# A graph network kernel: own features of 40 of 99 edge steps gathered ahead and loaded back, and 19 sets of edge statistics taken one step earlier

### What is the reference?

```python
def gcn_layer(x, W, b, src, dst, num_nodes):
    deg = segment_sum(ones, dst, num_nodes)
    dinv = where(deg > 0, rsqrt(deg), 0.0)
    norm = dinv[src] * dinv[dst]
    msg = (x @ W)[src] * norm[:, None]
    return segment_sum(msg, dst, num_nodes) + b

# gnn: three gcn_layers with self loops added to (src, dst)
h = maximum(layernorm(x), 0.0)
x = x + gnn(h, edge_index, W1, b1, W2, b2, W3, b3)
h = maximum(layernorm(x), 0.0)
X = h @ zeros((256, 256)).at[src, dst].set(edge_weight)   # only edges with both ends below 256 have a place in it
return x + X
```

### What does the change do?

`EARLY` holds the 40 steps e of the first pass with e mod 5 equal to 0 or 3. Their own rows are gathered in the lead-in, through eight places in the slots of `xe`, and SyncE stores them to `own_x` (`lay_down`). In the first pass such a step gathers only its sources; SyncE loads its own rows back from `own_x` right after the load of the dense tile's features (`load_early`), and ScalarE no longer stores them. On VectorE the statistics of the step behind a lone tile (e mod 5 equal to 0, so always an early one) are taken in the lone tile's step, ahead of the wait for the square root (`edge_stats`). Semaphores are shared to make room.

```diff
--- before.py
+++ after.py
@@ -50,6 +50,8 @@
 GAP = 4
 LATE = 7
 DEEP = 15
+EARLY = [e for e in range(STEPS) if 2 * e % 5 < 2]
+DEPTH = 8
 BIG = float(1 << 20)
 MAGIC = 1.5 * (1 << 23)
 assert HT % RING == 0 and TILES * PER >= E and DENSE % SLOTS == 0
@@ -204,11 +206,14 @@
         own_ld = sems("own_ld", SLOTS)
         plain_st = sems("plain_st", SLOTS)
         ox_st = sems("ox_st", SLOTS)
+        early_st = sems("early_st", DEPTH)
+        back_ld = sems("back_ld", SLOTS)
         v_st = [None, sems("v1_st", SLOTS), sems("v2_st", SLOTS)]
         xe_ld = sems("xe_ld", SLOTS)
         tg_ld = sems("tg_ld", SLOTS)
         v_ld = sems("v_ld", SLOTS)
-        deep_ld = sems("deep_ld", DEEP)
+        deep_ld = sems("deep_ld", max(DEEP - 2 * SLOTS, DEPTH))
+        early_ld = deep_ld[0:DEPTH]
         xd_ld = sems("xd_ld", SLOTS)
         out_sc = sems("out_sc", SLOTS)
 
@@ -374,14 +379,33 @@
         def gather_done(e):
             if edge_pass(e) < 3:
                 return v_ld[e % SLOTS], 32 * uses(STEPS, e)
-            j = e - 2 * STEPS
-            return deep_ld[j % DEEP], 32 * (j // DEEP + 1)
+            j = (e - 2 * STEPS) % DEEP
+            p, turn = j % SLOTS, 32 * ((e - 2 * STEPS) // DEEP + 1)
+            if j < SLOTS:
+                return v_ld[p], 32 * all_uses(2, p) + turn
+            if j < 2 * SLOTS:
+                return tg_ld[p], 32 * all_uses(1, p) + turn
+            j -= 2 * SLOTS
+            return deep_ld[j], 32 * len(range(j, len(EARLY), DEPTH)) * (j < DEPTH) + turn
 
         def uses(first, e):
             return len(range(e, first - 1, -SLOTS))
 
         def all_uses(k, p):
             return sum(e % SLOTS == p for e in range((k - 1) * STEPS, k * STEPS))
+
+        def early_slot(i):
+            s = i % DEPTH
+            return xe[:, s % SLOTS, 2 * (s // SLOTS):2 * (s // SLOTS) + 2, :]
+
+        def fetched(e):
+            return sum(32 if b in EARLY else 64 for b in range(e, -1, -SLOTS))
+
+        def kept(e):
+            return 16 * sum(b not in EARLY for b in range(e, -1, -SLOTS))
+
+        def brought_back(e):
+            return 16 * sum(b in EARLY for b in range(e, -1, -SLOTS))
 
         def edge_rows(e):
             return slice(2 * P * (e % STEPS), 2 * P * (e % STEPS + 1))
@@ -417,20 +441,41 @@
                 sp.dma_start(out[ROWS * d:ROWS * (d + 1), :].rearrange("(p j) d -> p j d", j=4), osb[:, d % SLOTS, :, :])\
                     .then_inc(o_st[d % SLOTS], 16)
 
+            def lay_down(first, last):
+                for i in range(first, min(last, len(EARLY))):
+                    sp.wait_ge(early_ld[i % DEPTH], 32 * (i // DEPTH + 1))
+                    sp.dma_start(own_x[edge_rows(EARLY[i]), :].rearrange("(p u) r -> p u r", p=P), early_slot(i))\
+                        .then_inc(early_st[i % DEPTH], 16)
+
+            def load_early(e):
+                if e in EARLY:
+                    if e == 0:
+                        for s in range(DEPTH):
+                            sp.wait_ge(early_st[s], 16 * len(range(s, len(EARLY), DEPTH)))
+                    sp.wait_ge(norm_done, e + 1)
+                    wait_past(sp, ox_st[e % SLOTS], kept(e - SLOTS))
+                    sp.dma_start(xe[:, e % SLOTS, 2:4, :], own_x[edge_rows(e), :].rearrange("(p u) r -> p u r", p=P))\
+                        .then_inc(back_ld[e % SLOTS], 16)
+
             for d in range(4):
                 load(d)
+            lay_down(0, 9)
             sp.wait_ge(ranks_ready, 1)
             sp.dma_start(rank_rows.rearrange("a (h t m) -> t (a h) m", h=2, m=P), ranks8[:, :, :]).then_inc(ranks_st, 16)
             sp.wait_ge(ranks_st, 16)
             sp.dma_start(keys[:, :], rank_rows.broadcast_to([P, TILES * P])).then_inc(keys_ld, 16)
             for d in range(4, LEAD):
+                lay_down(9 + 4 * (d - 4), 9 + 4 * (d - 3))
                 load(d)
                 store(d - 4)
+            lay_down(9 + 4 * (LEAD - 4), len(EARLY))
 
 
             sp.wait_ge(s_tab, 1)
             sp.dma_start(node_table.rearrange("(p l) k -> p (l k)", p=P), tab[:, :, :, :].rearrange("p s j k -> p (s j k)"))\
                 .then_inc(s_table, 16)
+            for e in range(SLOTS):
+                load_early(e)
 
             def load_own(e, k):
                 p = e % SLOTS
@@ -444,7 +489,7 @@
                 p = e % SLOTS
 
                 for q in range(SLOTS):
-                    sp.wait_ge(ox_st[q], 16 * all_uses(1, q))
+                    sp.wait_ge(ox_st[q], kept(STEPS - 1 - (STEPS - 1 - q) % SLOTS))
                 sp.wait_ge(fin_ready, e % STEPS + 1)
                 sp.dma_start(xe[:, p, 2:4, :], own_x[edge_rows(e), :].rearrange("(p u) r -> p u r", p=P))\
                     .then_inc(xd_ld[p], 16)
@@ -465,6 +510,8 @@
 
                 if is_dense(d):
                     load(d)
+                if edge_pass(es[0]) == 1 and es[0] >= SLOTS:
+                    load_early(es[0])
                 if edge_pass(es[4]) in (1, 2):
                     store_edges(es[4], edge_pass(es[4]))
                 if is_dense(back(d, 4)):
@@ -569,8 +616,15 @@
                            gather_done(e)[0])
 
             def gather_x(e):
-                for j in range(4):
+                for j in range(2 if e in EARLY else 4):
                     gather(xe[:, e % SLOTS, j, :], x, idx_ends_sb[:, e, j:j + 1], xe_ld[e % SLOTS])
+
+            for i, e in enumerate(EARLY):
+                wait_past(pool, early_st[i % DEPTH], 16 * (i // DEPTH))
+                for j in range(2):
+                    gather(early_slot(i)[:, j, :], x, idx_ends_sb[:, e, 2 + j:3 + j], early_ld[i % DEPTH])
+            for s in range(DEPTH):
+                pool.wait_ge(early_st[s], 16 * len(range(s, len(EARLY), DEPTH)))
 
             def step(es, d, c):
 
@@ -585,7 +639,7 @@
                         pool.wait_ge(s_table, 16)
                         pool.wait_ge(s_rep, 1)
                     pool.wait_ge(norm_done, e + 1)
-                    wait_past(pool, ox_st[p], 16 * turns(e))
+                    wait_past(pool, ox_st[p], kept(e - SLOTS))
                     for u in range(2):
                         gather(vv[:, e, 8 + 2 * u:10 + 2 * u], node_table, idx_tab[:, e, u:u + 1], tg_ld[p])
                     if e >= SLOTS:
@@ -674,20 +728,30 @@
                 v.tensor_tensor(osb[:, d % SLOTS, 2 * k:2 * k + 2, :], mm[k][:, :].rearrange("p (j d) -> p j d", j=2),
                                 xin[:, d % SLOTS, 2 * k:2 * k + 2, :], ALU.add).then_inc(mm_used, 1)
 
+            newest, measured = [None], set()
+
+            def edge_stats(e):
+
+                dve.wait_ge(xe_ld[e % SLOTS], fetched(e))
+                if e in EARLY:
+                    dve.wait_ge(back_ld[e % SLOTS], brought_back(e))
+                for j in range(4):
+                    v.bn_stats(st[:, 4 + j, :], xe[:, e % SLOTS, j, :])
+
             def step(es, d, c):
                 e, e2, e3 = es[0], es[2], es[3]
                 k, k2, k3 = edge_pass(e), edge_pass(e2), edge_pass(e3)
                 q, hi, r = c % 2, width(es, d), chain_row(es, c)
                 dense, added = is_dense(d), is_dense(back(d, 2))
                 n = 8 if k == 1 else 4 if dense else 0
+                if k == 1:
+                    newest[0] = e
+                if k == 1 and e not in measured:
+                    edge_stats(e)
                 if dense:
                     dve.wait_ge(x_ld[d % SLOTS], 16 * (d // SLOTS + 1))
                     for j in range(4):
                         last = v.bn_stats(st[:, j, :], xin[:, d % SLOTS, j, :])
-                if k == 1:
-                    dve.wait_ge(xe_ld[e % SLOTS], 64 * (turns(e) + 1))
-                    for j in range(4):
-                        last = v.bn_stats(st[:, 4 + j, :], xe[:, e % SLOTS, j, :])
                 if n:
                     last.then_inc(stats_done, 1)
                     stats[0] += 1
@@ -716,6 +780,10 @@
 
                     wait_past(dve, o_st[(d - 2) % SLOTS], 16 * ((d - 2) // SLOTS))
                     add(d - 2, 0)
+                if k == 0 and newest[0] is not None and newest[0] % EVERY == EVERY - 1 and newest[0] + 1 < STEPS \
+                        and newest[0] + 1 not in measured:
+                    measured.add(newest[0] + 1)
+                    edge_stats(newest[0] + 1)
 
                 if hi:
                     dve.wait_ge(sqrt_ready, c + 1)
@@ -774,7 +842,7 @@
                     j, p3 = e3 - 2 * STEPS, e3 % SLOTS
                     dve.wait_ge(xd_ld[p3], 16 * (j // SLOTS + 1))
                     if j < SLOTS:
-                        dve.wait_ge(ox_st[p3], 16 * all_uses(1, p3))
+                        dve.wait_ge(ox_st[p3], kept(STEPS - 1 - (STEPS - 1 - p3) % SLOTS))
                     wait_past(dve, out_sc[p3], 32 * (j // SLOTS))
                     dve.wait_ge(o_st[p3], 16 * (DENSE // SLOTS))
                     dve.wait_ge(fin_mm, j + 1)
@@ -1070,7 +1138,7 @@
                 if hi:
```

(2 more changed lines are left out.)

### What did one profiled run look like?

The page is one execution under the profiler, slowest core; times in us unless marked ns, Lnnn a source line. Parts: engine busy times, 40 slices in busy tenths (PEclk is TensorE's granted clock), DMA queues, the critical chain, the costliest instruction groups (busy, mean ns, idle before and its releaser), DMA issues.

```text
span 1926.9 us, 32188 instructions
## 1 busy us (share of the span) xinstructions
PE 1681.3 (87%) x8504; PEld 1343.3 (70%) x8504; DVE 1551.2 (81%) x5686; ACT 1146.3 (59%) x2662; POOL 1149.5 (60%) x1214
## 2 busy tenths in 40 slices
PE   7997898999898898989888888888988888897886
PEld 4665777777777777777667666677777777676775
DVE  7788999999999999999888888888756555565664
ACT  5656888888888888888556555556632222222221
POOL 4004777777777777775344444443537777777773
PEclk9998999999999999999999999999999999999998
DMA  4236999999999999999899999999866666666663
GB/s 153 77 110 202 322 340 337 345 323 340 343 337 330 342 345 335 334 345 332 258 333 328 334 324 327 326 328 322 278 209 209 197 194 203 189 205 194 198 203 104
DMA packets 212888, 522.87 MB, mean 271 GB/s; under 512 B 40519, under 2 KB 41952, under 8 KB 212581
## 3 DMA queue, kind: packets, MB, share of 16 engines
q1 hardware_dynamic: 144309, 367.78, 56.2%
q0 software_dynamic: 53856, 127.06, 22.2%
q10 hardware_dynamic: 14544, 25.97, 4.2%
HBM read 290.08 MB, written 233.96 MB: 272 GB/s over the span
## 4 chain that ended last, share of the span: by engine, by line
PE 30%; POOL 8%; issue 7%; DMA 3%; DVE 3%; ACT 0%; DVEq 0%; SPq 0%; POOLq 0%; ACTq 0%
PE bank L1223 10%; PE pair L1239 8%; POOL out L618 4%; PE bank L1265 4%; PE bank L1212 3%; DMA out<-osb,idx_out 2%; PE bank L1268 2%; PE bank L1219 1%; POOL hd L553 1%; POOL vout L553 1%; DMA xin<-in_x 1%; POOL olo L553 1%; POOL msg L553 1%; PE bank L1253 1%; DVE osb L782 1%
## 5 line engine op out<-in xcount | busy, mean ns | idle before, releaser
L1223 PE MATMUL bank<-W,hT 128*128 128x256 f32 x3136 | 744.9, 381 | 0.0
L1223 PEld LDWEIGHTS bank<-W,hT 128*128 128x128 f32 x3136 | 598.6, 191 | 86.2
L553 POOL DMA_INDIRECT xe<-in_x,idx_ends_sb x396 | 376.3, 950 | 122.1 <-issue 116.4
L553 POOL DMA_INDIRECT msg<-states,idx_slots x254 | 242.2, 953 | 317.7 <-PE pair L1239 203.6
L1239 PE MATMUL pair<-msg,S 128*128 128x258 f32 x904 | 283.9, 396 | 58.5 <-issue 52.2
L553 POOL DMA_INDIRECT vv<-node_table,idx_tab x198 | 187.3, 946 | 206.4 <-DMA node_table<-tab 124.3
L674 DVE TENSOR_TENSOR osb<-bank,xin 128x512 f32<-128x512 f32 x392 | 269.3, 687 | 22.7 <-PE bank L1223 21.1
L686 DVE BATCH_NORM_STATS2 st<-xin 128x6 f32<-128x256 f32 x784 | 274.1, 412 | 12.3 <-DMA xin<-in_x 12.0
L1212 PE MATMUL bank<-ident,xn 128*128 128x128 f32 x1568 | 211.0, 278 | 76.6 <-ACT xn L1052 76.6
L1212 PEld LDWEIGHTS bank<-ident,xn 128*128 128x128 f32 x1568 | 174.3, 141 | 134.7 <-ACT xn L1052 127.4
L1036 ACT ACTIVATE msg<-pair 1x258 f32<-1x258 f32 x449 | 165.6, 369 | 160.1 <-PE pair L1239 147.0
(11 more groups left out here) (169 smaller groups left out, 2318.0 us busy)
## 6 DMA issues: line engine op xcount, KB each, us to landing
xin<-in_x SPq DMA_DIRECT2D x196, 512.0 KB, 6.2
out<-osb SPq DMA_DIRECT2D x196, 512.0 KB
states<-vout SPq DMA_DIRECT2D x198, 258.0 KB, 4.6
rows<-states SPq DMA_DIRECT2D x198, 258.0 KB, 3.7
states<-msg SPq DMA_DIRECT2D x99, 258.0 KB, 7.6
own_x<-xe ACTq DMA_DIRECT2D x99, 256.0 KB
xe<-own_x SPq DMA_DIRECT2D x99, 256.0 KB, 3.2
xe<-in_x,idx_ends_sb POOLq DMA_INDIRECT x396
```

What stands on the lines that cost most here:

```text
L553: pool.indirect_dma_start(out=to, out_offset=None, in_=table, in_offset=bass.IndirectOffsetOnAxis(ap=index, axis=0), bounds_check=bound, o ...
L1223: last = t.matmul(mm[k][:, j * D:(j + 1) * D], hT[:, d % 2, k, o:o + P], W123[:, c, :], start=False, stop=j == 1 and c == DC - 1)
```

### What were the times without the change?

| what | value |
|---|---|
| median of three runs | 1924.61 us (1924.6 to 1928.92) |
| profiled execution, its own time | 1928.65 us |
| profiled execution, span of its page | 1926.9 us |
| busy over the span | PE 87%, VectorE (DVE) 81%, ScalarE (ACT) 59%, GpSimd (POOL) 60% |
| busy from 400 to 500 us, in the first pass | PE 90.26, DVE 94.53, ACT 87.83, POOL 72.95 us; DMA share 1.01, 338 GB/s |
| busy from 100 to 125 us, in the lead-in | PE 25.00, DVE 21.39, ACT 17.78, POOL 0.00 us; DMA share 0.30, 90 GB/s |

### Faster or slower?

Slower: a run takes 4.6% more time than it did.

The changed kernel took 2013.13 us (median of three runs, 2004.47 to 2025.19) beside 1924.61 us: a ratio of 1.0458, 95% interval [1.0369, 1.0547]. It is slower by 88.5 us.

A forecast was written before the change was run, and what follows sets the result against it. The prediction took VectorE to bind the first edge pass. Statistics ending 2.3 us later, less 1.4 us saved behind, lose 0.9 us per lone tile, 17 us in all: 1941 us, range 1925 to 1958; slower 0.69.

The forecast's parts named there:

- the rows come late: Load back behind a lone tile: needed 3.5 us after its issue, estimated to land after 5.4 us.
- the lead-in's extra work and the lighter traffic of the pass: Lead-in gathers and stores counted as zero; four in thirty gathers and 0.5 MB less per period called off the path.
- VectorE's own stand: VectorE at a lone tile: add ends about 504.37, the load lands at 506.2, the moved statistics end at 507.6.
- the price of that stand: Per lone tile: reciprocal 2.3 us later, less 1.4 us saved behind; 0.9 us lost, 17 us in all.
- the gain if the rows came in time: Strongest way to the other side: load lands within 3.5 us, square-root wait filled for nothing, 1906 us; faster 0.14.
- the forecast 19: First edge pass: 0.99 us saved per lone tile if the data were there, 19 us over 19 tiles.

### Why the prediction had the direction but not the size

**The main cause.** The changed kernel is 88.5 us slower (2013.13 beside 1924.61 us) because the load back for the step behind each of 19 lone tiles is issued too late for the statistics that were moved forward. Issued one step sooner, all else unchanged, the kernel took 1929.15 us beside 1929.72 us for the kernel before, ratio 1.0003 [0.9992, 1.0014]. With the statistics back in their own step and all the early gathers kept it took 1932.5 us, ratio 1.0018 [1.0005, 1.0032], so the added traffic is not the cause. The loss has two parts: VectorE stands before the late rows (50.9 us), and TensorE, late in its turn, makes VectorE wait once more (50.0 us).

**Right: the rows come late.** The prediction read from the timeline that VectorE would want the rows 3.5 us after the load's issue, and estimated a landing after 5.4 us from the landings of transfers in the same place of the queue. The loads back landed after 5.3 us in the median, 4.3 at least. That the lead-in's extra work and the lighter traffic of the pass are off the path also held, by the 1932.5 us with all of it in place. The Trainium skill, DMA: Bandwidth & Descriptors, section Anatomy of one DMA, gives a DMA a constant part of about 2.0 us beside one that grows with its bytes; that section speaks of DMAs issued from GpSimd, and no row here separates the two parts.

**Too small: VectorE's own stand.** From the landing of 5.4 us the prediction's sum gives VectorE a stand of about 1.8 us per lone tile; it stood 2.7 us (50.9 us in 19 waits). The median of 5.3 us is that of all loads back. The 19 that VectorE waited for kept it standing until 6.0 us after their issue in the mean (4.9 to 7.4 us), and it was ready for them 3.3 us after.

**The step that failed: the price of that stand.** The prediction charged VectorE's delay once, 0.9 us net per lone tile and 17 us in all, as if the other engines had slack to follow. They had not. VectorE stood before it had made the lone tile's scale and bias, so ScalarE's normalisation and TensorE's transposes of that tile were late too, and TensorE, working in program order, did the second half of the product of the tile before only behind them. VectorE came back to that product one step later and waited again: 50.0 us for TensorE where 3.3 were before. With that product put ahead of the transposes in the step behind a lone tile, and the load as late as in the change, this wait fell to 4.6 us and the kernel took 1956.07 us, ratio 1.0123 [1.0098, 1.0148]. With the same order and the load one step sooner it took 1922.48 us, ratio 0.9954. So with that order the late load costs 0.0169 of the time, about 33 us; with the order as it was it costs 1.0458 less 1.0003, about 88 us. By this estimate the late rows alone cost about twice the 17 us of the prediction, much as the longer stand would make it (0.9 us more for 19 tiles is another 17 us), and some 55 us, for which the prediction had no term, came through TensorE (the interval of 1.0458 alone is 17 us to either side).

Part of that was TensorE's clock. In the trace of the changed kernel the gap before the late transposes was 3.60 us at one lone tile; the granted clock behind it was 0.50 (1.2 GHz), and it was 1.00 again (2.4 GHz) once TensorE had worked without a break; eight products took 3.58 us instead of 1.89. In that profile the waits for TensorE behind 12 of the 19 lone tiles, those with such long times, come to 22 us more than if each were 1.35 us, as behind the 7 others. The Trainium skill, TensorE: Matmul & The Clock Gate, section What's actually happening, says that the default state is throttled and that activity releases the throttle; the trace agrees, 0.50 behind the gap and 1.00 after it.

**Wrong as well: the gain if the rows came in time.** Had the load landed in time, the prediction expected VectorE's wait for the square root, 0.99 us per lone tile, to be filled for nothing, and 1906 us. With the load one step sooner that wait went from 22.3 to 2.2 us in all, and the time did not move. VectorE got to its second add, in the step behind the lone tile, sooner and waited there for TensorE, 28.7 us in all; with no early gathers and only the statistics moved it was 27.9 us, and 1929.68 us. From the lone tile's scale and bias to that add there is a second path, through ScalarE's normalisation, TensorE's transposes and the product behind them. At one lone tile the stretch took 5.45 us before, all of it VectorE's work, and 5.46 us with 1.39 us of this work taken out: the other path was just as long and had no slack. And the scale itself came no sooner, 2.70 us after the start of the first add instead of 2.52, since 1.39 us of statistics stood where 0.99 us of wait had been. With TensorE's order changed on top of the sooner load the wait for TensorE fell to 4.0 us and the kernel took 1922.48 us, ratio 0.9954 [0.9936, 0.9973], so 9 us of the forecast 19 are there. The rest was probably lost to the transfers: the DMA share was 1.00 instead of 0.97 from 250 to 850 us, and there were 14.7 us of waits for rows that had come in time before.

**What stays open.** How the 50 us of waits for TensorE divide between order and clock is read from single tiles, not from a run. That the DMA engines hold back the last 10 us is read from their share and the landing times alone. The other order of TensorE was not tried on the kernel before, so it is not shown that its 9 us need the moved statistics; in the first edge pass of the kernel before VectorE did not wait for that product.

### What carries over to other kernels?

Before work is moved forward on an engine that runs in order, take from the timeline when its data is issued and when it would be wanted, and set the difference against landings in the same place of the same queue; the fix can be as small as issuing the load one step sooner. Then price a stand by what has not been made yet at that point: ahead of the results that other engines wait for, it can be paid again where their work comes back. A short regular wait on the busiest engine is a gain only if the path through the other engines has as much slack.

### What did the runs show of the hardware?

The forecast had no term for TensorE's granted clock. In the changed kernel TensorE stood still for 2.96 to 4.69 us ahead of the 12 late transposes that have the longer times in them or in the products behind them, and for 2.16 to 3.31 us ahead of the 7 that have not. Before the change no stretch of 100 us between 200 and 900 us had a mean clock below 1.00; after it the stretch from 250 to 850 us has a mean of 0.97, with VectorE, ScalarE and DMA all less busy as well. First before, then after (stretch, length, busy us of PE, PEld, DVE, ACT, POOL, then granted clock, DMA share, GB/s):

```profile
250.00:850.00 600.00, 540.45 (x2757) 434.46 (x2756) 563.26 (x2114) 522.10 (x1211) 445.49 (x471) 1.00 1.02 338
```

```profile
250.00:850.00 600.00, 502.90 (x2470) 409.33 (x2513) 512.86 (x1930) 474.98 (x1101) 348.85 (x369) 0.97 0.88 294
```

The landing of the same load went up with the DMA share: 5.3 us in the median at a share of 0.88 (the changed kernel), 5.8 at 0.97 (the load sooner) and 6.8 at 1.00 (the other order as well). With the other order and the load late it was 6.0 us at 0.95, so the two do not go strictly together.
